# Softmax sums transposed and spread by ScalarE, and a new order of projections, exponentials and outputs, in the patch attention of an eight-layer kernel

**Profile.** How to read it: one execution, slowest core, us unless ns; L and a number is a source line. 1 busy time by engine, 2 the same in 40 slices (tenths; PEclk the granted TensorE clock), 3 DMA queues, 4 the chain that set the end, 5 groups by cost and what they waited for, 6 DMA issues and landing times. The chain is left out here.

```text
span 3127.9 us, 44736 instructions
## 1 busy us (share of the span) xinstructions
PE 2876.8 (92%) x16404; PEld 2478.2 (79%) x16404; DVE 1994.3 (64%) x3493; ACT 1376.1 (44%) x3393; POOL 1322.3 (42%) x1178
## 2 busy tenths in 40 slices
PE   7999999999876886969999998998999999999967
PEld 6888888888765764758888886877999999999946
DVE  5777777778765787878988875345444444444453
ACT  3656556565521553234444432214434444443520
POOL 6455535544422653455555540004434434343420
PEclk9999999999987997989999999999999999999978
DMA  4112112112121002011111103101000101000000
GB/s 134 46 58 64 59 44 64 60 50 65 39 82 46 11 4 65 27 40 43 40 41 41 39 21 115 41 11 41 28 18 28 28 18 29 27 28 18 17 28 27
DMA packets 77832, 131.85 MB, mean 42 GB/s; under 512 B 10025, under 2 KB 23601, under 8 KB 77233
## 3 DMA queue, kind: packets, MB, share of 16 engines
q1 hardware_dynamic: 68112, 112.10, 11.7%
q10 hardware_dynamic: 9504, 16.91, 1.7%
HBM read 114.23 MB, written 14.75 MB: 41 GB/s over the span
## 5 line engine op out<-in xcount | busy, mean ns | idle before, releaser
L89 PE MATMUL a_pa<-a_wo,a_ot 128*128 128x512 f32 x2304 | 538.1, 391 | 9.6 <-issue 7.5
L89 PEld LDWEIGHTS a_pa<-a_wo,a_ot 128*128 128x128 f32 x2304 | 429.7, 188 | 104.6 <-issue 13.0
L362 DVE SCALAR_TENSOR_TENSOR a_nf_acc<-a_nf_t,a_nf_acc 128x512 f32<-128x512 bf16 (+1 forms) x462 | 403.1, 873 | 42.4 <-ACT a_nf_t L316 11.4
L316 ACT ACTIVATE a_nf_t<-a_nf_w,a_nf_shifts 128x512 bf16<-128x512 f32 (+1 forms) x495 | 321.7, 709 | 202.8 <-DVE a_nf_w L346 173.1
L89 PE MATMUL a_pa<-h_t,a_wqk 128*128 128x512 f32 x1536 | 373.7, 396 | 1.7 <-DVE h_t L773 1.7
L89 PEld LDWEIGHTS a_pa<-h_t,a_wqk 128*128 128x128 f32 x1536 | 282.3, 189 | 56.5 <-DVE h_t L773 1.9
L89 PE MATMUL a_pa<-a_wv,ctx_t 128*128 128x512 f32 x960 | 234.0, 400 | 30.6 <-POOL a_wv L532 15.7
L89 PE MATMUL a_pa<-ctx_t,a_wqk 128*128 128x512 f32 x960 | 227.5, 393 | 21.5 <-POOL a_wqk L1651 21.2
L89 PEld LDWEIGHTS a_pa<-a_wv,ctx_t 128*128 128x128 f32 x960 | 181.4, 192 | 68.6 <-POOL a_wv L1651 15.7
L89 PEld LDWEIGHTS a_pa<-ctx_t,a_wqk 128*128 128x128 f32 x960 | 181.7, 190 | 61.0 <-POOL a_wqk L1651 23.2
L1009 POOL TENSOR_TENSOR a_prob<-a_prob,a_inv 128x512 f32<-128x512 f32 x128 | 130.4, 1040 | 181.1 <-DVE a_inv L1375 181.1
(11 more groups left out here) (356 smaller groups left out, 6008.5 us busy)
## 6 DMA issues: line engine op xcount, KB each, us to landing
a_raw<-in_a_w SPq DMA_DIRECT2D x288, 256.0 KB, 2.6
a_nf_w<-in_nf ACTq DMA_DIRECT2D x32, 256.0 KB, 2.7
nf_rounded<-a_nf_acc ACTq DMA_DIRECT2D x32, 256.0 KB, 2.0
f_rows<-nf_rounded SPq DMA_DIRECT2D x22, 256.0 KB, 2.9
ctx_kept<-ctx_t SPq DMA_DIRECT2D x1, 4096.0 KB, 17.2
ctx_t<-ctx_kept SPq DMA_DIRECT2D x1, 4096.0 KB
f_cols<-nf_rounded SPq DMA_DIRECT2D x11, 256.0 KB, 3.7
a_ctx_raw<-in_ctxt SPq DMA_DIRECT2D x4, 512.0 KB, 6.5
```

The source lines that it names most:

```text
L89: ins = nc.tensor.matmul(out, lhs(a), rhs(b), start=first and i == 0, stop=last and i == 2)
L316: self.nc.scalar.activation(self.t[:, m % NF4_RING, cols], self.w[:, p % 2, cols], ACT.Identity, bias=self.shifts[:, u - 2:u - 1], scale=s ...
L362: ins = nc.vector.scalar_tensor_tensor(acc, t, c, acc, inner, outer)
```

**Starting point.**

| what | value |
|---|---|
| median of 3 runs | 3140.89 us (3140.7 to 3143.68) |
| the profiled execution's own time | 3129.63 us |
| span in its profile | 3127.9 us |
| share of the span busy: PE, PEld, DVE, ACT, POOL | 92%, 79%, 64%, 44%, 42% |
| this stage, from its first load's issue to its last addition | 988.9 to 1218.3 us |
| steps, from the first weighing to the end of the last | 1028.0 to 1200.5 us |

**Task.**

```python
# B = 8, D = 128, S = 512, W = 128, H = 8, DK = 64, dh = 8
# qp, vp, mp: qk, v, masks cut into B * 4 patches of D x W
q = jnp.einsum('ed,bdw->bew', Wq, qp) + bq[:, None]
k = jnp.einsum('ed,bdw->bew', Wk, qp) + bk[:, None]
val = jnp.einsum('ed,bdw->bew', Wv, vp) + bv[:, None]
scores = jnp.einsum('bhdi,bhdj->bhij', qh, kh) / sqrt(dh)
scores = jnp.where(mp[:, :, None, :] > 0, scores, -1000000000.0)
attn = jax.nn.softmax(scores, axis=-1)
o = jnp.einsum('bhij,bhdj->bhdi', attn, vh).reshape(BN, DK, W)
o = jax.nn.gelu(o, approximate=False)
out = jnp.einsum('de,bew->bdw', Wo, o) + bo[:, None]
out = out * masks
...
x = x + _L1_xattn_ref(_layernorm(x, axis=-1), ctx_4096, ...)
```

**Patch.** The sums leave PSUM by a ScalarE copy, are turned to 128 partitions x 32 by four transposes (`t`), inverted there by VectorE, spread by a ScalarE copy to 128x512, and turned back by four transposes (`r`). In a step ScalarE halves the projections ahead of the exponentials of step n+2. The second block's `q` moves from before the steps into step 0. All four rows of the first block's keys are placed by VectorE, none by GpSimd. All gelus and all eight outputs come after the steps, and the low parts of the gelu ahead of all outputs. The diff, cut to its core:

```diff
@@ -2284,24 +2284,30 @@
-    order = pair("k", 0) + pair("q", 0) + pair("k", 1) + [("v", 0, 0)] + pair("q", 1)
+    order = pair("k", 0) + pair("q", 0) + [("v", 0, 0)] + pair("k", 1)
     for n in range(NB * NP):
         order += patch_work(n)
-    return order + [("y", 4, 0), ("r", NB - 1, 0), ("y", 5, 0), ("y", 6, 0), ("y", 7, 0)]
+    return order + patch_end()
+
+
+def patch_end():
+
+    return [("t", NB - 1, 0), ("r", NB - 1, 0)] + [("y", b, 0) for b in range(NB)]
 
 
 def patch_work(n):
 
     b, s = n // NP, n % NP
-    work = {0: [("v", b + 1, 0)], 1: [("k", b + 2, 0), ("k", b + 2, 1)], 2: [("r", b - 1, 0), ("q", b + 2, 0)],
-            3: [("q", b + 2, 1)]}[s]
-    work = [key for key in work if 0 <= key[1] < NB]
-    if b == NB - 1 and s >= 2:
-        work += [("y", 2 * (s - 2) + i, 0) for i in range(2)]
-    return work
-
-
-def patch_attention_stage(nc, x, ident, ctx_in, mask_in, wqk_in, wv_in, wo_in, bqk_in, rows_in, sel_in, bv_in, bo_in):
+    if n == 0:
+        return [("q", 1, 0), ("q", 1, 1)]
+    work = {0: [("v", b + 1, 0)], 1: [("t", b - 1, 0), ("k", b + 2, 0), ("k", b + 2, 1)],
+            2: [("q", b + 2, 0)], 3: [("r", b - 1, 0), ("q", b + 2, 1)]}[s]
+    if n == 1:
+        work = [("v", 1, 0)] + work
+    return [key for key in work if 0 <= key[1] < NB]
+
...
+            rest_of_ctx(0)
             pool.wait_ge(kd_zero, 2)
-            place_keys(0)
-            rest_of_ctx(0)
+            pool.wait_ge(kd_first, 4)
...
@@ -2485,9 +2491,16 @@
                     for s in range(NP):
                         ins = mm3(nc, out[:, s * DK:(s + 1) * DK], lambda p: cp[:, b % 2, p, s * P:(s + 1) * P],
                                   lambda p: w[:, p, 4 * P:])
+                elif kind == "t":
+                    pe.wait_ge(sums_kept, b + 1)
+                    for s in range(NP):
+                        ins = nc.tensor.transpose(out[:, s * PH:(s + 1) * PH], sums[DK:VW, s * P:(s + 1) * P],
+                                                  ident[DK:VW, DK:VW])
                 elif kind == "r":
-                    pe.wait_ge(rs_done, b + 1)
-                    ins = nc.tensor.matmul(out, sel[DK:VW, :], rs[DK:VW, :], start=True, stop=True)
+                    pe.wait_ge(spread_done, b + 1)
+                    for s in range(NP):
+                        ins = nc.tensor.transpose(out[:, s * P:(s + 1) * P],
+                                                  spread[:, s, :, :, :].rearrange("p i h d -> p (i h d)"), ident[:, :])
...
             def keep_weighed(b):
-                act.wait_ge(rs_done, b + 1)
+                act.wait_ge(pv_ready, NP * (b + 1))
+                if b > 0:
+                    act.wait_ge(pj_ready, made_count["t", b - 1, 0])
+                nc.scalar.activation(sums[DK:VW, :], pov[DK:VW, b % 2, :], ACT.Copy).then_inc(sums_kept, 1)
                 nc.scalar.activation(o_all[side(b), b // 2, :], pov[0:DK, b % 2, :], ACT.Copy).then_inc(o_kept, 1)
+
+            def spread_inverse(b):
+                act.wait_ge(pj_used, made_count["t", b, 0])
+                if b > 0:
+                    act.wait_ge(pj_ready, made_count["r", b - 1, 0])
+                nc.scalar.activation(spread[:, :, :, :, :].rearrange("p s i h d -> p (s i h) d"),
+                                     rs[:, :, :, :].rearrange("p s i h -> p (s i h)")[:, :, None].broadcast_to([P, NP * 2 * PH, DH]),
+                                     ACT.Copy).then_inc(spread_done, 1)
...
                 minus_hi(key)
             split_ctx(1)
             exp(0)
-            for key in tiles[4:6]:
+            for key in tiles[5:7]:
                 minus_hi(key)
             split_h(2)
             exp(1)
-            for key in tiles[7:9]:
-                minus_hi(key)
             copy_weights(0)
             for n in range(N):
                 b, s = n // NP, n % NP
                 if n + 1 < N:
                     copy_weights(n + 1)
+                if s == 2 and b > 0:
+                    spread_inverse(b - 1)
+                for key in patch_work(n):
+                    if key[0] in "kq":
+                        minus_hi(key)
                 if n + 2 < N:
                     exp(n + 2)
                 if s == 0 and b > 0:
@@ -2634,14 +2660,11 @@
                     split_h(b + 3)
                 if s == 0 and b + 2 < NB:
                     split_ctx(b + 2)
-                for key in patch_work(n):
-                    if key[0] in "kq":
-                        minus_hi(key)
-                if n == N - 3:
-                    for pair in range(NB // 2 - 1):
-                        gelu(pair)
+            gelu(0)
             keep_weighed(NB - 1)
-            gelu(NB // 2 - 1)
+            spread_inverse(NB - 1)
+            for pair in range(1, NB // 2):
+                gelu(pair)
 
...
@@ -2687,9 +2710,26 @@
                 if b >= BY_POOL:
                     nc.vector.tensor_tensor(x[:, b, :], x[:, b, :], y[:, b % 2, :], ALU.add).then_inc(x_done, 1)
 
+            def inverse(b):
+                key = ("t", b, 0)
+                dve.wait_ge(pj_ready, made_count[key])
+                total = bank(key)[:, 0:NP * PH].rearrange("p (s h) -> p s h", h=PH)
+                if b > 0:
+                    dve.wait_ge(spread_done, b)
+                nc.vector.reciprocal(rs[:, :, :, :], total[:, :, None, :].broadcast_to([P, NP, 2, PH])).then_inc(pj_used, 1)
...
                 if b >= 4:
@@ -2746,39 +2780,33 @@
             dve.wait_ge(pj_used, 2)
             dve.wait_ge(gone_set, 1)
             dve.wait_ge(kd_zero, 2)
-            for i in range(1, 4):
+            for i in range(4):
                 place_rows(nc.vector, 0, i).then_inc(kd_first, 1)
             for key in tiles[2:4]:
                 work(key)
             shifted(0)
-            dve.wait_ge(kd_first, 3)
-            for key in tiles[4:6]:
+            dve.wait_ge(vp_zero, 1)
+            work(tiles[4])
+            dve.wait_ge(kd_first, 4)
+            for key in tiles[5:7]:
                 work(key)
             shifted(1)
-            dve.wait_ge(vp_zero, 1)
-            for key in tiles[6:9]:
-                work(key)
             for n in range(N):
                 b, s = n // NP, n % NP
                 if n + 2 < N:
                     shifted(n + 2)
-                if s == 0 and b > 0:
-                    inverse(b - 1)
                 if s == 0 and b + 3 < NB:
                     apply(b + 3)
-                if n == N - 2:
-                    dve.wait_ge(mask_loaded, 16)
-                    for pair in range(NB // 2 - 1):
-                        rest_of_gelu(pair)
                 for key in patch_work(n):
                     work(key)
-            inverse(NB - 1)
-            work(tiles[-5])
-            work(tiles[-4])
-            work(tiles[-3])
-            rest_of_gelu(NB // 2 - 1)
-            for key in tiles[-2:]:
-                work(key)
+            dve.wait_ge(mask_loaded, 16)
+            work(("t", NB - 1, 0))
+            rest_of_gelu(0)
+            work(("r", NB - 1, 0))
+            for pair in range(1, NB // 2):
+                rest_of_gelu(pair)
+            for b in range(NB):
+                output(b)
             dve.wait_ge(x_added, BY_POOL)
             dve.wait_ge(x_done, NB - BY_POOL)
```

More of the change, by code:

```diff
@@ L2285, in pair, with patch_attention_stage @@
         return [(kind, b, t) for t in range(2)]
-    order = pair("k", 0) + pair("q", 0) + pair("k", 1) + [("v", 0, 0)] + pair("q", 1)
+    order = pair("k", 0) + pair("q", 0) + [("v", 0, 0)] + pair("k", 1)
     for n in range(NB * NP):
         order += patch_work(n)
-    return order + [("y", 4, 0), ("r", NB - 1, 0), ("y", 5, 0), ("y", 6, 0), ("y", 7, 0)]
+    return order + patch_end()
+def patch_end():
+    return [("t", NB - 1, 0), ("r", NB - 1, 0)] + [("y", b, 0) for b in range(NB)]
 def patch_work(n):
     b, s = n // NP, n % NP
-    work = {0: [("v", b + 1, 0)], 1: [("k", b + 2, 0), ("k", b + 2, 1)], 2: [("r", b - 1, 0), ("q", b + 2, 0)],
-            3: [("q", b + 2, 1)]}[s]
-    work = [key for key in work if 0 <= key[1] < NB]
-    if b == NB - 1 and s >= 2:
-        work += [("y", 2 * (s - 2) + i, 0) for i in range(2)]
-    return work
-def patch_attention_stage(nc, x, ident, ctx_in, mask_in, wqk_in, wv_in, wo_in, bqk_in, rows_in, sel_in, bv_in, bo_in):
+    if n == 0:
[5 more added lines that the diff above has]
+    return [key for key in work if 0 <= key[1] < NB]
+def patch_attention_stage(nc, x, ident, ctx_in, mask_in, wqk_in, wv_in, wo_in, bqk_in, rows_in, bv_in, bo_in):
     st = Stage(nc, "a1")
@@ L2325, in patch_attention_stage @@
     rows_of = next_at("rows", [P, 3])
-    sel = next_at("sel", [P, P])
     bv = next_at("bv", [P, DK])
@@ L2344, in patch_attention_stage @@
     ep = next_at("ep", [P, 2, PH, P])
-    rs = next_at("rs", [P, D])
+    sums = next_at("sums", [P, D])
+    rs = next_at("rs", [P, NP, 2, PH])
+    spread = next_at("spread", [P, NP, 2, PH, DH])
     o_all = next_at("o_all", [P, NB // 2, D])
```

(50 more changed lines are left out.)

**Predicted.** A VectorE-ScalarE chain was taken to pace the steps with projections, TensorE becoming the limit. Savings of 15 + 4 + 3 + 1.5 - 1.5 = 22 us gave 3119 us, between 3109 and 3131.

**Effect.** The edit saved 1.3% of the run time.

In four runs of each kernel the median went from 3140.8 to 3095.8 us, 45.0 us less; the ratio is 0.9866, with a 95% interval of 0.9841 to 0.9891. The time was forecast at 3119 us, between 3109 and 3131: the direction was right, the size was not. A later set, 17 runs of the kernel before and 4 of the changed one, gave 3137.16 and 3099.05 us, a ratio of 0.988 (0.9867 to 0.9893).

A forecast was written before the change was run, and what follows sets the result against it.

The forecast's parts named there:

- the two mechanisms: Steps with projections: halving leaves the exponential's chain, loop falling to some 4.1 us; inversion on 64 columns instead of 512.
- The steps: Six blocks with projections: 2.5 us a block credited, not the full 5 to 6, together 15 us saved.
- a chain of VectorE and ScalarE: Steps with projections: differences, exponential, ScalarE's halving, VectorE's half, maxima set the pace, 5.14 us by their sum.
- TensorE would be the next limit: Steps with projections: TensorE becomes the limit, 19.1 of a 22 us block busy; one matmul for eight transposes a wash.
- The rival that TensorE was the limit already: Steps: nothing won, two-bank ring stalls TensorE, end pays some 8 us for all outputs: 3149 us; slower had chance 0.05.
- The inversions: Last two blocks: two inversions of 6.7 us together go, of which 4 us were counted as saved.
- an eighth of 3.35: VectorE's inversion once a block: on 64 columns instead of 512 it should take 0.42 us.
- The gelus ahead of the last weights: Last two blocks: three gelus in ScalarE's way before the last weights, about 3.8 us, counted as 3 saved.
- The start: Before the steps: four placings on VectorE but a shorter prologue, 1.5 us saved.
- The end: After the steps: four more outputs at 1.25 us each by GpSimd's additions, less its 3.35 us inversion: about 1.5 lost.

**Why the forecast was too small.**

22 us less were forecast. The stage lost 36.4 us, from 229.4 to 193.0, and the medians 45.0. The direction and the two mechanisms were right; two terms were mis-sized, the larger because a busy share was read as a floor.

**The steps, the main cause.** The forecast saw that without the inversion a chain of VectorE and ScalarE paced the steps: 5.14 us by its sum, with steps 5.06 us apart in the trace where no inversion is near. Putting the halving ahead of the exponential was to break the chain, and the short inversion was to free VectorE; from both the sum could have had 5 to 6 us a block. It took 2.5, because TensorE's matmuls were busy for 19.1 of 22 us and that was taken as nearly the shortest a block could get. This is the step that failed. From weighing to weighing a block took 22.8 us before and takes 17.9 us after the change, 4.9 less, with almost the same matmuls (130 and 136 records). From step 4 to step 24, counted by the start of each step's weighing, the stage saved 24.0 us (113.45 to 89.44), where all of steps 0 to 24 had been given 15. That TensorE would be the next limit was right.

That TensorE was no limit before is shown by doing the eight transposes of the exponentials twice in every step, some 0.8 us more work: the kernel before took 113.34 us for these 20 steps instead of 113.45, the changed kernel 105.37 instead of 89.44. So in these steps TensorE had at least 0.8 us of slack a step before and has none now. Matmul records overlap: a projection's three matmuls stand as one row of 0.95 us when nothing follows, each record being 0.40 to 0.48 us long while the next starts 0.2 to 0.3 us later. In a stretch full of waits their ends count as busy; back to back they are covered by what comes next. Weight loads, busy 14.78 of 22.00 us before and 16.12 of 18.00 after, told more of the room. The Trainium skill, page "Perfetto Trace Analysis", section "Identifying the Most-Contended Engine", says that the busy share of matmuls is not a good measure of how near a kernel is to what TensorE can do, and names that of weight loads as one of two better ones. These rows agree, 67% before and 90% after.

**The rival that TensorE was the limit already** was named as the way to be slower, with 3149 us. The doubled transposes refute it for steps 4 to 24.

**Two parts, each worth about the same.** The new order of the halvings alone, put into the kernel before, saved 13.9 us from step 4 to 24, the turned sums alone 13.5, both together 24.0, 3.4 us short of their sum. With the order alone three of a block's four steps already took what they take in the changed kernel, where TensorE sets 4.2 to 5.0 us a step; the sums could add only what the step with the inversion still lost, some 2 us a block. In the whole stage the order alone saved 16.9 us, the sums 23.2, both 36.2 and the full change 36.4.

**The inversions.** For the last two blocks, which have no projections, 4 us were counted for two inversions, and from step 24 to 30 4.1 were measured. That they agree is partly luck. All of it lies in steps 24 to 26; steps 27 to 29 took 10.7 us before and 10.8 after, so the inversion in step 28 had cost these steps nothing. The turned sums alone gave 3.5 us of it, and a second profile of the kernel before had 27.7 us in this stretch for 26.5. The forecast of an eighth of 3.35, 0.42 us, was a little low: 0.56. If the time is linear in the columns, a column costs (3.355 - 0.558) / (512 - 64) = 6.2 ns and about 0.16 us are fixed; this is an estimate from the two sizes.

**The gelus ahead of the last weights**, three of them on ScalarE in step 30, are the second term that was mis-sized. They were counted at 3 us, by ScalarE's time alone; from step 30 to the end of the last weighing 8.1 us went. The table load of 1.28 us and TensorE's wait for a bank behind the division of the sums were not in the term, and the last weighing took 3.69 us before and 1.97 after, with TensorE's granted clock 0.76 on average in this stretch before and 1.00 after, in the columns of the earlier trace rows:

```profile
1186.90:1200.50 13.60, 10.26 (x50) 7.51 (x50) 5.08 (x8) 6.87 (x10) 2.53 (x2) 0.76 0.01 2
```

```profile
1158.60:1164.10 5.50, 4.76 (x42) 4.52 (x43) 0.17 (x1) 3.92 (x6) 0.00 (x0) 1.00 0.00 0
```

Nor does this need the new end. From step 30 to the last addition the kernel before took 31.4 us and the changed one 24.0. With the gelus and outputs moved alone it took 25.2 us, with the sums turned alone 25.4, and with everything but the gelus and outputs moved 22.9: either takes the wait away, and together they give little more.

**The start and the end.** The start was to give 1.5 us. The first weighing came 2.5 us earlier, but steps 0 to 4 took 1.8 us longer, 0.7 gained in all, and not by the new start: from the first load to step 4 the kernels with the old start and the new order took 55.8 us (with the turned sums) and 56.1 (without), those with the new start 57.3 and 57.1 (the whole change, twice) and 56.1 (gelus and outputs put back). TensorE idled ahead of step 0 and did its weighing at the 1.2 GHz level (granted clock 0.50) in 3.66 us instead of 1.94. The two weighings, before and after, and the busy time of the stretch around the second:

```profile
1027.98 1.94 PE L2530 MATMUL a_pov<-a_ep,a_vp 128*72 128x128 f32 x16 [0.31 <-ACT a_ep L2591]
```

```profile
1026.06 3.66 PE L2544 MATMUL a_pov<-a_ep,a_vp 128*72 128x128 f32 x16 [1.51 <-ACT a_ep L2603]
```

```profile
1026.00:1030.00 4.00, 3.94 (x19) 3.97 (x20) 2.94 (x3) 0.00 (x0) 3.84 (x3) 0.50 0.02 4
```

The end was to lose 1.5 us and lost 0.6 from the end of the last weighing on.

**The rest of the 45 us.** The terms add up to 36.4 us in the stage, against 22 forecast. Outside the stage the profiles show no gain, 2898.5 and 2900.9 us before, 2901.5 and 2902.6 after. The forecast started from a median of 3140.89 us; runs of the same kernel scatter from 3130 to 3147 us, and in a larger set the two medians differ by 38.1 us. Had the stage's 36.4 been forecast, the time would have come to 3104.5 us, below the 3109 to 3131 us given; so the scatter is not what made it miss. Where in the other stages the scatter arises stays open.

**What to carry to other kernels.**

When a chain paces a loop, price its removal by the next limit, and take that limit from starts of instructions packed back to back or from weight loads, not from the busy share of matmuls in a loop that waits. Doubling some of an engine's work is a cheap test: if the time stays, the engine had slack; if it grows, look for gaps on the engine too, since the added work may lie on a chain. On an engine that works in order, put what others wait for ahead of what is needed later, and give a costly operation per element many partitions and few columns.

**What the runs showed of the hardware.**

- The inversion on VectorE took 3.355 us for 8x512 and 0.558 us for 128x64, with twice as many results: between these two shapes its time went with the columns, not with the elements.
- Placing keys in the start, 32x1024 each, took VectorE 1.22 us a row with GpSimd idle (the last three rows of the changed kernel), and 3.25 us for the row that it began while GpSimd was placing one (the kernel before); that one took GpSimd 3.28 us, and later ones 2.34 to 2.38. These are rows of two traces; the sharing was not tested by itself.
- The same last rows ran at different granted clocks: with the gelus back in the steps 1.00 and then 0.69 in the final 22 us, with order and sums alone 0.71 and then 0.50 in the final 19. That may be the 2.4 us by which their stages differ; it was not settled.
